# An adaLN transformer block on one core: the row-score products of the first eleven steps issued twice

### What is the reference?

```python
# x: (2, 1024, 128) f32; 16 heads of 8; 8 experts, top 2, FF 512
mod = (_silu(c) @ wmod).reshape(2, 6, 1, -1)
sa, ca, ga, sb, cb, gb = (mod[:, n] for n in range(6))   # ga, gb held away from zero
h = _layernorm(x) * (1 + ca) + sa
q, k, v = h @ w_q.T, h @ w_k.T, h @ w_v.T                 # 16 heads
weights = softmax(einsum('bqhd,bkhd->bhqk', q, k) * scale)
x = x + ga * (einsum('bhqk,bkhd->bqhd', weights, v) @ w_o.T)
h = _layernorm(x) * (1 + cb) + sb
x = x + gb * ffn(h)        # gelu(h w1) w2 of the experts of 512 token rows, weighted, + bias
```

### Which lines change?

In steps -22 to -12 (`q < -LEAD_COL`, with LEAD_COL 11 and LEAD_ROW 22) each row-score product is issued twice in a row with the same operands, into the same bank; the second overwrites the first. There are four such products a step, so 44 more. The semaphore is raised by the last one.

```diff
                 if a == 0:
                     pe.wait_ge(s["max_done"], MT * u + m + 1)
-                mm = pe.matmul(row_scores[m % 2][:, a, :], q_buf[buf][rows, pair, t * P:(t + 1) * P],
-                               k_buf[buf // 2][rows, pair, a * 512:(a + 1) * 512], start=True, stop=True)
+                for _ in range(2 if q < -LEAD_COL else 1):
+                    mm = pe.matmul(row_scores[m % 2][:, a, :], q_buf[buf][rows, pair, t * P:(t + 1) * P],
+                                   k_buf[buf // 2][rows, pair, a * 512:(a + 1) * 512], start=True, stop=True)
                 if a == 1:
                     mm.then_inc(s["row_mm"], 1)
```

### What does the profiler show before the change?

One profiled execution on the slowest core, in us unless ns is written; L12 is line 12 of the kernel. 1 busy time (PEld: TensorE's weight loads), 2 busy tenths in 40 slices (PEclk: granted clock), 3 DMA queues, 4 the chain that ended last, 5 costly groups with the idle time before them and its releaser, 6 DMA issues.

```text
span 463.4 us, 8321 instructions
## 1 busy us (share of the span) xinstructions
PE 426.4 (92%) x2470; PEld 125.0 (27%) x2470; DVE 362.2 (78%) x465; ACT 331.0 (71%) x660; POOL 30.9 (7%) x95
## 2 busy tenths in 40 slices
PE   7688699999999999999999999999999999899996
PEld 7421311222222222222222222222221233244442
DVE  6788888889989898988989898989989815254333
ACT  1623267888888888988888888978888888633442
POOL 2014200400000000000000000000000000000000
PEclk9956759999999999999999999999999999999999
DMA  5383440001001000100110020001000061022120
GB/s 152 79 262 94 137 137 1 1 20 47 22 2 52 15 19 0 51 30 0 35 29 17 0 51 13 17 1 51 30 2 2 0 257 39 24 75 84 68 69 23
DMA packets 25578, 23.28 MB, mean 50 GB/s; under 512 B 3778, under 2 KB 22724, under 8 KB 25428
## 3 DMA queue, kind: packets, MB, share of 16 engines
q1 hardware_dynamic: 25120, 22.81, 16.4%
q10 hardware_dynamic: 436, 0.20, 0.2%
HBM read 14.30 MB, written 7.36 MB: 47 GB/s over the span
## 4 chain that ended last, share of the span: by engine, by line
PE 56%; DVE 21%; issue 13%; ACT 6%; DMA 2%; POOL 1%; DVEq 1%; ACTq 1%; SPq 0%; POOLq 0%
DVE negmax L752 19%; PE ps L968 17%; PE ps L922 13%; PE ps L940 7%; PE ps L1003 6%; PE ps L996 6%; ACT probs L561 4%; PE ps L882 2%; PE ps L955 2%; DMA w_nat<-in_L_attn_w_v_dram 1%; PE ps L988 1%; DMA k_buf<-k_rows 1%; PE ps L887 1%; DVE o_rec L758 1%; POOL resid L444 0%
## 5 line engine op out<-in xcount | busy, mean ns | idle before, releaser
L752 DVE TENSOR_REDUCE negmax<-ps 128x1 f32<-128x1024 f32 x256 | 301.7, 1219 | 31.4 <-PE ps L922 29.9
L561 ACT ACTIVATE probs<-ps 128x512 f32<-128x512 f32 x512 | 274.9, 598 | 61.9 <-PE ps L940 60.1
L940 PE MATMUL ps<-q_buf,k_buf 50*128 50x512 bf16 x512 | 169.0, 389 | 7.2 <-ACT mrow_sb L539 2.5
L922 PE MATMUL ps<-k_buf,q_buf 48*128 48x512 bf16 x512 | 158.5, 400 | 17.0 <-DVE negmax L752 13.2
L968 PE MATMUL ps<-probs,v_st 128*9 128x512 f32 x1024 | 135.1, 601 | 0.0
L922 PEld LDWEIGHTS ps<-k_buf,q_buf 48*128 48x128 bf16 x512 | 35.3, 94 | 166.9 <-DVE negmax L752 130.2
L940 PEld LDWEIGHTS ps<-q_buf,k_buf 50*128 50x128 bf16 x512 | 37.6, 93 | 61.1 <-ACT probs L561 51.5
L831 DVE TENSOR_TENSOR probs<-probs,gate_b 128x512 f32<-128x512 f32 x32 | 22.2, 692 | 30.2 <-ACT probs L602 30.2
L602 ACT ACTIVATE probs<-ps 128x512 f32<-128x512 f32 x32 | 18.9, 597 | 30.2 <-PE ps L996 30.2
L1003 PE MATMUL ps<-probs,w_sb 128*128 128x512 f32 x64 | 32.4, 593 | 0.6 <-DVE probs L831 0.6
L996 PE MATMUL ps<-h_t,w_sb 128*128 128x512 f32 x64 | 32.8, 594 | 0.0
(11 more groups left out here) (96 smaller groups left out, 163.8 us busy)
## 6 DMA issues: line engine op xcount, KB each, us to landing
w_sb<-in_L_ffn_w_dram SPq DMA_DIRECT2D x16, 256.0 KB, 2.8
q_buf<-q_rows SPq DMA_DIRECT2D x32, 96.0 KB, 2.1
k_buf<-k_rows SPq DMA_DIRECT2D x16, 192.0 KB, 3.2
gate_b<-gate_rows SPq DMA_DIRECT2D x1, 2048.0 KB, 8.1
q_rows<-split SPq DMA_DIRECT2D x3, 384.0 KB, 3.7
v_st<-v_all SPq DMA_DIRECT2D x8, 144.0 KB, 2.1
x_sb<-in_L_attn_x_dram SPq DMA_DIRECT2D x4, 256.0 KB, 4.7
q_buf<-mrow_sb SPq DMA_DIRECT2D x64, 2.0 KB
```

Source lines behind the costliest of these rows:

```text
L561: ac.activation(probs[:, kt % PRING, COL_HEADS[p], :], ps[:, ring_bank(q, "exp", p), :], ACT.Exp, scale=SCALE).then_inc(s["exp_done"], 1)
L752: v.tensor_reduce(negmax[:, pair, par, t:t + 1], row_scores[m % 2].rearrange("p a k -> p (a k)"), AX.X, ALU.max, negate=True).then_inc(s[" ...
L922: mm = pe.matmul(row_scores[m % 2][:, a, :], q_buf[buf][rows, pair, t * P:(t + 1) * P], k_buf[buf // 2][rows, pair, a * 512:(a + 1) * 512] ...
L940: pe.matmul(ps[:, ring_bank(q, "exp", p), :], k_buf[buf // 2][rows, pair, kt * P:(kt + 1) * P], q_buf[buf][rows, pair, :], start=True, sto ...
```

### What were the times without the change?

| | before |
|---|---|
| median of 3 runs (lowest to highest) | 465.36 us (464.26 to 466.11) |
| profiled execution, time | 465.24 us |
| its span | 463.4 us |
| granted TensorE clock, mean of the span | 0.961 |
| TensorE busy | 426.4 us (92%) |
| VectorE busy | 362.2 us (78%) |
| ScalarE busy | 331.0 us (71%) |

### What happened to the run time?

Run time went up by 0.65%.

The changed kernel took 468.93 us (median of 9 runs, 466.18 to 471.69) against 464.73 us of the kernel before beside it (9 runs, 463.41 to 467.26). The ratio is 1.0065, with a 95% interval of 1.0034 to 1.0096: a little slower, about 3 us by this ratio; the two medians lie 4.2 us apart. The profiled execution after took 468.95 us with a span of 467.2 us and a mean granted clock of 0.960 (before 0.961).

The account below looks back on a forecast made before the run. It took VectorE's row maxima and, at projections or turns, TensorE to pace the first eleven steps in turn. Extra products +3.5, clock gains -1.9 and -1.2 summed to +0.4 us: 465.8 us, range 461.5 to 470.0.

Parts of the forecast that it names:

- the gains set against it, from the clock: Full clock after 55 us, -1.9 us, and in the value projection if the 42 to 48 us dip goes, -1.2 us.
- Two engines hold the pace in turn, and doubled products are hidden where VectorE does: First eleven steps: VectorE paces with 22 maxima of about 1.22 us, TensorE where a projection or turn stands between row scores.
- the stretch around 50 us, counted as filled at no cost: Between 50 and 55 us, TensorE busy 2.45 of 5 us: doubled products nearly fill it free, since VectorE paces it.
- Four more products cost 1.6 us a step, in three steps, 1.3 us of it hidden, +3.5 us: Three low-clock steps up to 35 us: 4.8 us for the added products, about 1.3 us hidden in the third, +3.5 us.
- With the stretch around 50 us filled, the clock stays up behind 55 us, -1.9 us: Two steps between value products at 63.45 and 71.07 us take 2 x 2.87 us instead of 7.62: -1.9 us.
- If the dip at 42 to 48 us goes too, -1.2 us: Without the low clock at 42 to 48 us, the value projection of 2.49 us halves: -1.2 us.
- The way to the slower side that the forecast named: Dip at 42 us stays, two more doubled steps at low clock: +3.2 us, no -1.2, about 470 us; slower 0.30.
- the way to the faster side: Filled gaps return the clock some 6 us before 38 us, saving most of the 3.5 us: about 462.7 us; faster 0.27.

Follow-up runs that it names:

- the run with the moved products: Kernel before, plus two unread products behind the projection or turn of steps -22 to -19, -16, -15, row products issued once: 469.87 us, ratio 1.0101.

### Why the time rose by 0.65% where none was forecast

The range (461.5 to 470.0 us) held the 468.93 us, and the sum (+0.4 us, no change) missed by about 3 us. That the range held is in part luck: the cost came out near its forecast by two errors that cancelled, and the gains set against it, from the clock, did not come. The main cause of the loss: in the six steps with a projection or a turn TensorE sets the pace, and the second issue adds its own time there. Doubled in these six steps alone (24 of the 44 products), the kernel took 469.28 us against 465.47 (ratio 1.0083, interval 1.0041 to 1.0126), with about 0.86 us more for each of them at the low clock; doubled in the other five alone, it took 465.92 us (1.0027, 0.9991 to 1.0064). With two further products in each of the same six steps that no maximum waits for, and none doubled, it took 469.87 us, though at a lower clock. Where the clocks agree, these products cost 1.70 us in three steps, and doubling 2.56 us. So most of the loss there is the time taken up on TensorE; the rest goes with a later start of the maxima.

Point by point:

1. *Two engines hold the pace in turn, and doubled products are hidden where VectorE does:* right in kind. From the value projection to the first value products the changed kernel lost only 0.5 us. But the stretch around 50 us, counted as filled at no cost, was not all paced by VectorE. In the first step behind the value projection VectorE waited for the row products, which took 0.98 us instead of 0.59 at the full clock; a value projection that was 0.3 us shorter hid most of this. The run with the five steps alone lost about 1.5 us up to the third value products, in part there and in part in a doubled step at the low clock, which took 3.03 us of TensorE against two maxima of 1.22 us each.

2. *Four more products cost 1.6 us a step, in three steps, 1.3 us of it hidden, +3.5 us:* both factors were wrong and nearly cancelled. I multiplied the 0.40 us between two products of the same half of the partitions by four. But two of the four come from each half, and the halves run side by side: four products took 1.04 us and eight 1.90 us at the low clock, so 0.86 us a step. The Trainium skill says as much in "TensorE: Matmul & The Clock Gate", Part 3 on packing small matmuls, where products in different row groups of the array overlap. The trace agrees: 1.04 us for four, with 0.40 us between two of one half. And not three steps paid but six: the projection of step -16 came 3.05 us and the value projection 3.92 us later. At the start of the projection of step -20, where I had most of the 3.5 us paid, the loss was 1.77 us.

3. *With the stretch around 50 us filled, the clock stays up behind 55 us, -1.9 us:* this step failed, and it is the largest part of the miss. TensorE was busy for 4.15 of 5 us between 50 and 55 us, and for 4.72 in the next 5, against 2.45 of 5 before, yet the clock fell at about 57.4 us and was back only at about 74.5 (before: 55.2 and 68.9). From the first to the third value products it took 74.86 - 66.78 = 8.08 us, not the hoped-for 5.74 and more than the 7.62 of before: +0.46 instead of -1.9. With three issues in the steps ahead of the fall, and 4.28 of 5 us busy, the clock fell as well. So I had taken the idle time in front of the fall for its cause, and filling it did not prevent the fall.

4. *If the dip at 42 to 48 us goes too, -1.2 us:* it did not go, it moved to about 44 to 50.6 us. The projection of step -16 took 2.00 us as before, and the value projection 2.18 us instead of 2.49: -0.3. The term was also too large for what it counted: the 2.49 us were not all at the low clock, which ended at 48.4 us before. At the low clock throughout, in the run with the moved products, the value projection took 3.71 us; half of that, an estimate for the full clock, is 0.6 us less than 2.49, not 1.2.

5. The way to the slower side that the forecast named (the dip stays, and two more doubled steps run at the low clock, about 470 us) is the one that came nearest. Steps -16 and -15 ran doubled in the dip. Step -15 added 0.87 us, and step -16, whose eight products took 3.02 us against 1.59 for four before, 1.4 us; the forecast had 1.6 for each.

6. What did come early was the clock's first return, named as the way to the faster side: about 30 us instead of 38 us. But it fell again from 33.5 to 37 us, and the gain was about 1 us: counted from the first row product, the projection of step -19 began 2.4 us late (12.76 against 10.39 us) and ended 1.4 us late (13.89 against 12.46). The same doubling without the products of the other five steps had no early return and was 4.9 us late by the value projection, the whole change 3.9 us. This is one reason why the two halves of the change (+4.8 and +1.5 us by the profiles) add up to more than the whole (+4.9 us). Both kernels issue the same products up to step -19, so the doubling alone does not bring the early return; what does stays open.

Measured, the sum is: +3.92 us up to the value projection, +0.5 from there to the first value products, and +0.46 to the third, where the low clock lasted longer: +4.88 us in the profile from the first row product on, and 3 us by the ratio of the runs (4.2 us between their medians). The profile's total and the ratio differ in part because the clock and the start of the pipeline vary from run to run (first row product at 23.98 to 26.28 us in six profiles).

Open: what would hold the clock in this part of the kernel. In no profile here did it stay up behind 58.3 us.

### What carries over to other kernels?

Before extra work is put on an engine "for the clock", find the steps in which that engine sets the pace: there extra products are paid in full, here about 0.86 us a step at the low clock, and only steps in which another engine still has work to finish are candidates. A fall of the clock behind an idle stretch does not show that filling the stretch prevents it; count such a gain only after a run has shown it. And price a product by what a whole group of its kind takes, since products from different halves of the array overlap and a start-to-start distance of one half counts them twice.

### What did the runs show of the hardware that was not expected?

The clock can stay at its low level while TensorE is busy without a break: between 30 and 35 us of the run with the moved products it was busy for 5.00 of 5 us at 0.50, and the low level lasted from about 21 to 55 us, with one idle stretch of 1.3 us at 40 us. Before the change the clock was low from 24.5 to 38.2 us, and TensorE was busy for 12.00 of 12 us between 26 and 38 us. The two halves of the partitions overlap almost fully also at the low clock: 1.04 us for two products on each half, where two on one half alone took 1.03 us, and 1.90 us for four on each.
